# Starting the expert steps on 47 full row tiles beside the last five token tiles of an attention and mixture-of-experts kernel

## The chip, the core and the metric

The kernel runs on one core of a Trainium2 chip. The core has TensorE (PE: matrix products, with PEld its weight loads), VectorE (DVE), ScalarE (ACT), GpSimd (POOL) and SyncE (SP, which here only issues DMAs), each with its own instruction stream; they meet through semaphores alone. The metric is the device time of one execution in microseconds.

## What is computed

One transformer layer on x of 4 x 1024 tokens and 128 features, in float32: attention with 16 heads of 8 features, layer norm, a mixture of 8 experts of which each token takes two, layer norm.

```
x = layernorm(x + attention(x))             # softmax(q k^T / sqrt(8)) v, output projection
logits = x @ Wr + br                        # (4096, 8)
pr, idx = top_k(logits, 2);  w = softmax(pr)
for e in range(8):                          # cw is w at the two chosen experts, 0 elsewhere
    h = silu(x @ W1[e] + b1[e]) * (x @ W2[e] + b2[e])       # 512 wide
    y += (h @ W3[e] + b3[e]) * cw[:, e]
x = layernorm(x + y)
```

## The kernel before

The attention runs in eight macros `m` (half of the queries of one batch), each of four units `uu` (four heads) of eight key blocks `kt`. TensorE computes scores, a second set of score blocks for the row maxima (`max_block`), and the product with the values (`weigh`); ScalarE does the exponentials, VectorE the maxima.

Beside unit `uu` of macro `m` the engines finish token tile e = 4(m - 1) + uu, 128 tokens of the macro before. Its stages lie one `kt` apart, each engine doing its share at its place in the written order: GpSimd's `fetch`; TensorE's `epi_transpose`, `epi_back`, `epi_out`, `epi_x1T`, `epi_logits`, and `epi_ranks` in the unit after; VectorE's `normalise`, `residual`, `first_norm`, `route` and, in the unit after, `place`; ScalarE's copies `out_T` and `x1_T`; GpSimd's `deviation`, `number`, `keep_x1`, `choose`, `exponent` and `send`. `choose` makes the one-hot rows from which `epi_ranks` counts how many earlier tokens chose the same expert; `place` turns this into a row number, and `send` scatters the tile's 256 rows (two per token) into `x_disp` in HBM, where each expert has a region.

Tiles 28 to 31 have no macro after theirs. They are finished after the loop, stage by stage for all four at once (`each` on TensorE, `whole` on VectorE). VectorE then clears `pad_row` and builds the table `step_i`: which region and which expert each of the 71 steps takes (64 full tiles, and 7 more for partly filled ones). SyncE writes eight tiles of end rows (`pad_row`) behind each region's last row, waits for them and for all rows, and begins the loads.

An expert step `j` (slot `k` = j mod 6) takes 128 rows of one expert: SyncE's `load_step` reads region and expert into registers, and loads rows `x_s` and the expert's vector `wb` (W2 and the biases) into the slot; ScalarE copies W1 (`first_weights`) and applies silu; TensorE does `up(j)` (16 instructions of 128 x 128), `rows_T(j + 2)` (one transpose), `down(j - 1)` (8 instructions); VectorE does `hidden(j)`, the copy of the transposed rows, and `result(j - 1)`; GpSimd's `scatter(j - 1)` sends y to `y_disp`. `load_step(j)` waits for `result(j - 6)`. At the end SyncE loads all of y back, and the last layer norm runs in eight pieces.

A wait written as `hold` or `settle_apart` is a wait followed by an increment of a semaphore that nobody reads (`pool_passed`, `dve_passed`, `sp_passed`); a wait written as `settle` or `wait_ge` goes with the next instruction.

## Time and profile before

| | us |
|---|---|
| three runs: median (lowest to highest) | 1176.87 (1170.79 to 1178.53) |
| the profiled execution: its time, its span in the trace | 1173.42, 1171.7 |
| last product of the attention loop ends | 883.1 |
| first `up` of the experts starts | 927.9 |
| last scatter ends, end of span | 1140.5, 1171.7 |

The span is from the first to the last instruction in the trace; the time has 1.7 us around it. The rows below are from that one execution. Times in them count from the span's start. A releaser is what a wait ended on, as far as semaphore events show it; the busy time of TensorE is modelled, so that it says little by itself.

### The profile page before, as it was taken

To read this page: it belongs to the slowest core of one execution; us is meant where nothing else is said; L and a number is where in the kernel's file an instruction comes from. 1 tells how busy PE (TensorE), PEld (TensorE's weight loads), DVE (VectorE), ACT (ScalarE), POOL (GpSimd) and SP (SyncE) were. 2 spreads that over 40 slices of the span, in tenths; PEclk is the share of its full clock that TensorE was granted. 3 is DMA by queue.
4 is the path that set the end of the run, shared out by engine and by line. 5 is a ranking of instruction groups with operands and counts; after the bars stand their busy time and mean duration, and the time that the engine had idled before them with its cause. 6 is when DMAs were issued, how large, how long until landed. Compare 5 with 4: busy or idle time off the path is not lost.

```text
span 1171.7 us, 21335 instructions
## 1 busy us (share of the span) xinstructions
PE 1050.5 (90%) x6443; PEld 465.7 (40%) x6443; DVE 907.6 (77%) x2474; ACT 686.8 (59%) x1051; POOL 356.0 (30%) x752
## 2 busy tenths in 40 slices
PE   3689999999999999999999999999994399999970
PEld 1122223333333333333322232222222399999970
DVE  3678888888888888888888888888835366766655
ACT  2026666666666676666666666666682255555544
POOL 5001111333433333433323232222332233333333
PEclk8559999999999999999999999999997699999995
DMA  4861121223113121211213111111030344444425
GB/s 121 205 180 32 31 68 33 57 45 74 38 37 73 38 61 40 74 39 37 63 40 61 38 40 37 36 36 37 6 82 5 113 162 165 162 160 160 163 92 215
DMA packets 57548, 92.43 MB, mean 79 GB/s; under 512 B 12390, under 2 KB 34534, under 8 KB 55126
## 3 DMA queue, kind: packets, MB, share of 16 engines
q1 hardware_dynamic: 50492, 79.38, 24.5%
q0 software_dynamic: 4464, 9.45, 2.5%
q10 hardware_dynamic: 2480, 2.24, 0.7%
q8 instruction: 54, 0.88, 0.3%
q14 instruction: 58, 0.48, 0.1%
HBM read 48.68 MB, written 18.37 MB: 57 GB/s over the span
## 4 chain that ended last, share of the span: by engine, by line
PE 79%; DVE 9%; SPq 5%; DMA 4%; issue 3%; ACT 1%; POOL 0%; ACTq 0%; DVEq 0%; POOLq 0%
PE block_ps L389 23%; PE acc L414 21%; PE score L403 17%; PE score L564 7%; DVE block_max L758 5%; PE acc L572 2%; PE block_ps L572 2%; DMA q_mem<-wb 2%; SPq L349 1%; PE misc L422 1%; SPq L351 1%; PE misc L380 1%; SPq L348 1%; SPq L350 1%; DVE stats L1038 1%
## 5 line engine op out<-in xcount | busy, mean ns | idle before, releaser
L758 DVE TENSOR_REDUCE block_max<-block_ps 128x1 f32<-128x512 f32 x1024 | 666.1, 683 | 114.9 <-PE block_ps L389 109.8
L663 ACT ACTIVATE probs<-score 128x1024 f32<-128x1024 f32 x512 | 501.5, 1022 | 275.6 <-PE score L403 275.4
L414 PE MATMUL acc<-probs,v_grp 128*9 128x512 f32 x2048 | 268.5, 596 | 0.4 <-ACT probs L663 0.4
L389 PE MATMUL block_ps<-k_mem,q_mem 72*128 72x512 bf16 x512 | 202.9, 409 | 28.7 <-DMA k_mem<-k_dram 19.1
L389 PE MATMUL block_ps<-spare,q_mem 72*128 72x512 bf16 x512 | 190.4, 384 | 5.0
L403 PE MATMUL score<-q_mem,k_mem 75*128 75x512 bf16 x512 | 154.5, 383 | 0.0
L403 PE MATMUL score<-q_mem,spare 75*128 75x512 bf16 x512 | 151.5, 379 | 0.3 <-ACT probs L663 0.2
L389 PEld LDWEIGHTS block_ps<-k_mem,q_mem 72*128 72x128 bf16 x512 | 48.7, 99 | 229.4 <-DVE block_max L758 203.1
L389 PEld LDWEIGHTS block_ps<-spare,q_mem 72*128 72x128 bf16 x512 | 48.2, 98 | 200.2 <-DVE block_max L758 195.1
L564 PE MATMUL score<-xT_s,k_mem 128*128 128x128 f32 x952 | 120.2, 278 | 0.9 <-issue 0.4
L1244 POOL DMA_INDIRECT y_disp<-y_s,dest_s x71 | 67.6, 953 | 154.7 <-DVE y_s L1013 145.9
L564 PEld LDWEIGHTS score<-xT_s,k_mem 128*128 128x128 f32 x952 | 113.4, 194 | 2.6 <-issue 2.0
L691 ACT ACTIVATE probs<-score,k_mem 128x128 f32<-128x128 f32 x192 | 54.9, 369 | 70.4 <-PE score L564 70.4
L1000 DVE SCALAR_TENSOR_TENSOR probs<-score,k_mem,probs 128x128 f32<-128x128 f32 x192 | 54.1, 345 | 44.7 <-ACT probs L691 41.8
L1148 POOL DMA_INDIRECT x_disp<-xrow,pos_u x56 | 58.9, 1052 | 73.1 <-issue 73.1
L403 PEld LDWEIGHTS score<-q_mem,spare 75*128 75x128 bf16 x512 | 49.6, 99 | 40.7 <-ACT probs L663 6.4
L403 PEld LDWEIGHTS score<-q_mem,k_mem 75*128 75x128 bf16 x512 | 50.7, 99 | 37.6 <-issue 1.6
L414 PEld LDWEIGHTS acc<-probs,v_grp 128*9 128x9 f32 x2048 | 30.4, 88 | 75.4 <-issue 67.3
L1121 POOL CAST top_f<-top_i 128x2 f32<-128x2 uint32 x28 | 5.2, 184 | 173.2 <-DVE top_i L826 173.2
L686 ACT COPY k_mem<-w 128x512 f32 x71 | 44.9, 633 | 14.7 <-issue 14.7
L691 ACT ACTIVATE probs<-score,q_mem 128x128 f32<-128x128 f32 x92 | 26.3, 369 | 30.6 <-PE score L564 30.6
L1000 DVE SCALAR_TENSOR_TENSOR probs<-score,q_mem,probs 128x128 f32<-128x128 f32 x92 | 25.9, 344 | 20.5 <-ACT probs L691 20.5
(196 smaller groups left out, 973.1 us busy)
## 6 DMA issues: line engine op xcount, KB each, us to landing
k_mem<-wb SPq DMA_DIRECT2D x48, 324.0 KB
q_mem<-q_dram SPq DMA_DIRECT2D x32, 288.0 KB
k_mem<-k_dram SPq DMA_DIRECT2D x48, 192.0 KB
spare<-k_dram SPq DMA_DIRECT2D x48, 192.0 KB
q_mem<-wb SPq DMA_DIRECT2D x23, 324.0 KB, 2.5
x_s<-x_disp SPq DMA_DIRECT2D x71, 65.0 KB, 1.8
spare<-y_disp SPq DMA_DIRECT2D x8, 512.0 KB, 6.6
q_dram<-parts SPq DMA_DIRECT2D x18, 128.0 KB, 2.4
```

The source lines that it names most:

```text
L389: nc.tensor.matmul(block_ps[n][:, :], q_rows[slot][0:ROWS, q:q + P], k_rows[slot][0:ROWS, h, n * HALF:(n + 1) * HALF], start=True, stop=Tr ...
L403: ins = nc.tensor.matmul(score[pr][:, hh, :], k_rows[slot][:, h, kt * P:(kt + 1) * P], q_rows[slot][:, h * HALF:(h + 1) * HALF], start=Tru ...
L414: ins = nc.tensor.matmul(acc[32 * h:32 * h + VW, :], v_grp[slot][:, kt, h, :], probs[:, kt % 2, h, :], start=(kt == 0), stop=(kt == KT - 1 ...
L564: ins = nc.tensor.matmul(score[k % 2][:, n, c * P:(c + 1) * P], w, xT_s[:, k % 2, :], start=True, stop=True)
L572: ins = nc.tensor.matmul(yp[k % 2][:, 0:HID], hid_s[:, k % 2, c, :], w3[:, bass.ds(e, 1), c, :].rearrange("p e o -> p (e o)"), start=(c == ...
L663: nc.scalar.activation(probs[:, kt % 2, 2 * pr:2 * pr + 2, :], score[pr][:, :, :], ACT.Exp, scale=SCALE).then_inc(exp_done[pr], 1)
L686: nc.scalar.copy(w1_s[:, slot, :].unsqueeze(1), w1[:, bass.ds(e, 1), :]).then_inc(s["w1_ready"], 1)
L691: nc.scalar.activation(gate_s[:, k % 2, c, :], score[k % 2][:, 0, c * P:(c + 1) * P], ACT.Silu, bias=wb_s[k][:, DFF + c:DFF + c + 1]).then ...
L758: nc.vector.tensor_reduce(block_max[:, odd, i % 2, i // 2:i // 2 + 1], block_ps[i % 2][:, :], AX.X, ALU.max).then_inc(s["max_done"], 1)
L1000: nc.vector.scalar_tensor_tensor(out=hid_s[:, k % 2, c, :], in0=score[k % 2][:, 1, c * P:(c + 1) * P], scalar=wb_s[k][:, DFF + FC + c:DFF ...
L1148: nc.gpsimd.indirect_dma_start(out=x_disp[:, :], out_offset=bass.IndirectOffsetOnAxis(ap=pos_u[:, at + rr, k:k + 1], axis=0), in_=rows[:, ...
L1244: nc.gpsimd.indirect_dma_start(out=y_disp[:, :], out_offset=bass.IndirectOffsetOnAxis(ap=dest_s[:, k, 0:1], axis=0), in_=y_s[:, k, :], in_ ...
```

## The change

The work on the last tiles and the expert steps are put into one written order. The table is built twice. `early_table`, in the last unit of the last macro, counts the rows that tiles 0 to 26 have put into each region; 27 tiles give 54 row tiles, of which at most 7 are lost to the eight regions' partial ones, so 47 full tiles are there whatever the routing (`EARLY`). They become steps 0 to 46. `late_table` appends the other 24 steps once tile 31 is placed (steps 33 to 37). SyncE begins loads when tiles 0 to 26 have been sent. Tiles 28 to 31 go through their stages again with one step between stages (`tile_stage`, called at the end of each step by TensorE, VectorE and ScalarE, and ahead of `scatter(j)` by GpSimd); tile 27's `place` and `send` lie there too. The end rows are written by SyncE ahead of load 40 and waited for at load 47. The transposed rows go through one PSUM buffer in place of two, and slot 5's expert vector lies in the part of `x_all` that is read out. Every `hold` and `settle_apart` becomes a plain wait, and the three semaphores go.

```diff
@@ -36,6 +36,7 @@
 STEPS = T * TOPK // P + E - 1
+EARLY = (TILES - 5) * TOPK - E + 1
...
@@ -59,15 +60,6 @@
 
     def settle(self):
         self.eng.wait_ge(self.sem, self.at)
-
-    def settle_apart(self, passed):
-        hold(self.eng, self.sem, self.at, passed)
-
-
-def hold(eng, sem, value, passed):
-
-    eng.wait_ge(sem, value)
-    eng.sem_inc(passed, 1)
 
 
 def build(nc, x, xT, wqT, wkT, wvT, woT, s_q, s_k, s_v, s_o, b_q, b_k, b_v, b_o,
...
@@ -327,24 +322,35 @@
                 sp.wait_ge(v_ready[slot], 2 * MACROS)
             for e in range(E):
                 sp.dma_start(w3[:, e, :, :], W3[e].rearrange("(c f) o -> f c o", c=FC)).then_inc(s["ld_ffn"], 16)
-            sp.wait_ge(s["pad_steps"], 3)
-            for e in range(E):
-                row = sp.value_load(pad_i[0:1, e:e + 1], min_val=e * REGION, max_val=e * REGION + T)
-                sp.dma_start(x_disp[bass.ds(row, P), :], pad_row[:, e, :]).then_inc(s["pad_sent"], 16)
-
-
             for rr in range(4):
-                sp.wait_ge(row_sent[rr], TILES // 4 * TOPK * 16)
-            sp.wait_ge(s["pad_sent"], E * 16)
+                sp.wait_ge(row_sent[rr], (LAST // 4 - rr // 3) * TOPK * 16)
             sp.wait_ge(s["dump_sent"], 16)
+            sp.wait_ge(s["ld_ffn"], FFN_LOADS * 16)
+            sp.wait_ge(score_ready[1], (4 * MACROS - 2) * KT)
+            sp.wait_ge(s["tile_ready"], LAST)
             sp.wait_ge(s["table_ready"], 1)
 
-            sp.wait_ge(s["ld_ffn"], FFN_LOADS * 16)
+            def end_rows():
+
+                sp.wait_ge(s["pad_steps"], 3)
+                for e in range(E):
+                    row = sp.value_load(pad_i[0:1, e:e + 1], min_val=e * REGION, max_val=e * REGION + T)
+                    sp.dma_start(x_disp[bass.ds(row, P), :], pad_row[:, e, :]).then_inc(s["pad_sent"], 16)
+
+            def all_rows_there():
+                for rr in range(4):
+                    sp.wait_ge(row_sent[rr], TILES // 4 * TOPK * 16)
+                sp.wait_ge(s["pad_sent"], E * 16)
+                sp.wait_ge(s["table_ready"], 2)
 
             def load_step(j, k, first, last):
 
                 if not first:
                     sp.wait_ge(s["y_steps"], (j - SLOTS + 1) * 3 + 6)
+                if j == PLACED + 8:
+                    end_rows()
+                if j == EARLY:
+                    all_rows_there()
                 row = sp.value_load(step_i[0:1, 0, j:j + 1], min_val=0, max_val=X_ROWS - P)
                 e = sp.value_load(step_i[0:1, 1, j:j + 1], min_val=0, max_val=E - 1)
...
             def down(j, k, e):
+                if j == 0:
+                    pe.wait_ge(s["ctx_ready"], 4 * MACROS + 1)
                 pe.wait_ge(s["hid_steps"], (j + 1) * FC)
...
                     down(j - 1, (k - 1) % SLOTS, e)
+                tile_stage(j)
+
+            def tile_stage(j):
+
+                uu, kt = j // KT, j % KT
+                e = LAST + uu
+                if kt == 0 and uu <= 4:
+                    epi_ranks(e - 1, (uu - 1) % 4, misc, e)
+                if uu < 4:
+                    if kt == 2:
+                        pe.wait_ge(s["place_steps"], e * PLACE_STEPS + FREE)
+                    stage = {2: epi_transpose, 3: epi_back, 4: epi_out, 6: epi_x1T, 7: epi_logits}.get(kt)
+                    if stage:
+                        stage(e, uu, misc, *([e + 1] if stage is epi_back else []))
 
             pe.wait_ge(s["table_ready"], 1)
+            pe.wait_ge(s["ld_ffn"], FFN_LOADS * 16)
+            pe.wait_ge(s["max_done"], 4 * MACROS * MAX_BLOCKS + 2)
             rows_T(0, 0)
             rows_T(1, 1)
+            weigh(4 * MACROS - 1, KT - 1, 1)
+            pe.wait_ge(exp_done[0], 4 * MACROS * KT + 1)
+            pe.wait_ge(exp_done[1], 4 * MACROS * KT + 1)
             expert_steps(pe, step)
             down(STEPS - 1, LAST_STEPS - 1, pe.value_load(step_i[0:1, 1, STEPS - 1:STEPS], min_val=0, max_val=E - 1))
...
+                if j + 2 == EARLY:
+                    act.wait_ge(s["table_ready"], 2)
                 if not (last and k >= LAST_STEPS - 2):
                     first_weights(j + 2, k % 2)
+                uu, kt = j // KT, j % KT
+                if uu < 4 and kt == 3:
+                    out_T(LAST + uu, uu, misc)
+                if uu < 4 and kt == 6:
+                    x1_T(LAST + uu, uu, misc)
 
             act.wait_ge(s["ld_ffn"], FFN_LOADS * 16)
             act.wait_ge(s["table_ready"], 1)
             for slot in range(2):
                 first_weights(slot, slot)
+            keep_context(MACROS - 1, GROUPS - 1)
             expert_steps(act, step)
...
+            def early_table(part):
+
+                if part == 0:
+                    dve.wait_ge(s["place_steps"], (LAST - 1) * PLACE_STEPS + FREE)
+                    count_tiles(0)
+                elif part == 1:
+                    tb.did(nc.vector.tensor_copy(cum[:, 0, 4:4 + E], n_tiles[:, :]))
+                    tb.did(nc.vector.tensor_scalar(offset[:, 2, :], n_tiles[:, :], -float(P), float(REGION), ALU.mult, ALU.add))
+                    tb.settle()
...
+            def tile_stage(j):
+
+                uu, kt = j // KT, j % KT
+                e = LAST + uu
+                tile = [(e, uu, misc)]
+                if kt == 0 and uu <= 4:
+                    for part in range(3):
+                        place([(e - 1, (uu - 1) % 4, misc)], part)
+                if uu < 4:
+                    if kt == 1 and uu == 0:
+                        blank_rows()
+                    if kt == 2:
+                        for part in range(2):
+                            normalise(tile, part)
+                    if kt == 4:
+                        for part in range(3):
+                            residual(tile, part)
+                    if kt == 5:
+                        first_norm(e, uu, misc, False, e + 1)
+                    if kt == 7:
+                        for part in range(3):
+                            route(tile, part)
+                if j == PLACED:
+                    dve.wait_ge(s["place_steps"], TILES * PLACE_STEPS + FREE)
+                    pad.did(nc.vector.tensor_copy(pad_i[:, :], base[0:1, :]))
+                if PLACED < j <= PLACED + 5:
+                    late_table(j - PLACED - 1)
...
             exponent(LAST - 1, 3)
-            send(LAST - 1, 3, LAST)
-            hold(pool, s["ln_steps"], TILES * LN_STEPS, s["pool_passed"])
...
+
+            def tile_stage(j):
+
+                uu, kt = j // KT, j % KT
+                e = LAST + uu
+                if kt == 0 and uu < 4:
+                    fetch(e, uu)
+                if kt == 0 and uu <= 4:
+                    send(e - 1, (uu - 1) % 4, e)
+                if uu < 4:
+                    if kt == 4:
+                        deviation([(e, uu)])
+                    if kt == 5:
+                        number(e, uu)
+                        keep_x1(e, uu)
+                    if kt == 7:
+                        choose(e, uu)
+                        exponent(e, uu)
 
             def scatter(j, k):
-                hold(pool, s["y_steps"], (j + 1) * 3 + 6, s["pool_passed"])
+                pool.wait_ge(s["y_steps"], (j + 1) * 3 + 6)
                 nc.gpsimd.indirect_dma_start(
                     out=y_disp[:, :], out_offset=bass.IndirectOffsetOnAxis(ap=dest_s[:, k, 0:1], axis=0),
                     in_=y_s[:, k, :], in_offset=None).then_inc(y_sent[k], 16)
 
             for j in range(STEPS):
+                tile_stage(j)
                 scatter(j, j % Y_SLOTS)
...
```

On TensorE, at the end of the attention loop: `acc` takes the product with the values, `misc` the stages of a tile, `score` and `block_ps` are PSUM banks. Before:

```order
L440 MATMUL misc<-router,x1T 128x8 [waits x1T_out]
L414 MATMUL acc<-probs,v_grp1 9x512 [waits exp_done1,exp_done0]
L414 MATMUL acc<-probs,v_grp1 9x512 x3
L446 MATMUL misc<-chosen,before 128x8 [waits choose_steps]
L447 MATMUL misc<-chosen,ones 128x8
L422 MATMUL score0<-ident,ctx_t 128x128 [waits place_steps,ctx_ready,tile_ready,exp_done1,exp_done0]
```

Now:

```order
L446 MATMUL misc<-router,x1T 128x8 [waits x1T_out]
L542 MATMUL block_ps0<-ident,x_s 128x128 [waits step_in0,max_done,xsT_out,ld_ffn,table_ready]
L542 MATMUL block_ps0<-ident,x_s 128x128 [waits xsT_out,step_in1]
L420 MATMUL acc<-probs,v_grp1 9x512 [waits exp_done1,exp_done0]
L420 MATMUL acc<-probs,v_grp1 9x512 x3
L550 MATMUL score0<-xT_s,k_mem0 128x128 [waits w1_ready,xsT_out,exp_done1,exp_done0]
L550 MATMUL score0<-xT_s,k_mem0 128x128 x7
L542 MATMUL block_ps0<-ident,x_s 128x128 [waits xsT_out,step_in2]
L452 MATMUL misc<-chosen,before 128x8 [waits choose_steps]
L453 MATMUL misc<-chosen,ones 128x8
```

The transposes of the first two row tiles stand ahead of the last product with the values, the first `up` behind it, and the ranks of tile 27 behind that; before, the stages of four tiles came next.

On GpSimd, after the loop (x_disp takes a tile's rows, y_disp a step's). Before, from tile 27's second scatter on; three more pairs of scatters follow, and then the steps' 71 in a row:

```order
L1148 DMA x_disp<-xrow,pos_u 34816x130
L1234 TENSOR_SCALAR rstd<-mv 128x4 [waits ln_steps]
L1236 TENSOR_TENSOR rstd<-rstd,pows 128x4 [waits pool_ln]
L1140 COPY q_mem1<-tok_no 128x2 x4
L1148 DMA x_disp<-q_mem1,pos_u 34816x130 [waits place_steps,numbered,x1_kept]
L1148 DMA x_disp<-q_mem1,pos_u 34816x130
```

Now, from the first scatters on:

```order
L1291 DMA y_disp<-y_s,dest_s 10240x128 [waits y_steps] x4
L1145 TENSOR_SCALAR rstd<-mv 128x1 [waits ln_steps]
L1148 TENSOR_TENSOR rstd<-rstd,pows 128x1 [waits pool_ln]
L1291 DMA y_disp<-y_s,dest_s 10240x128 [waits y_steps]
L1178 COPY xrow<-tok_no 128x2 [waits x1_done]
L1153 COPY xrow<-xrow 128x128 [waits x1_done]
L1291 DMA y_disp<-y_s,dest_s 10240x128 [waits y_steps] x2
L1159 CAST top_f<-top_i 128x2 [waits route_steps]
L1162 TENSOR_SCALAR onehot<-expert_no,top_f 128x8 [waits choose_steps]
L1162 TENSOR_SCALAR onehot<-expert_no,top_f 128x8
L1164 TENSOR_TENSOR chosen<-onehot 128x8 [waits choose_steps]
```

The tile's stages now stand between scatters: `choose` (top_f, onehot, chosen) of a tile is queued behind two scatters, and its rows are sent ahead of the next ones.

On SyncE, where the end rows (pad_i) are written. Before, their last one and the first load:

```order
L332 TENSOR_LOAD pad_i
L332 ISA x2
L333 ISA
L333 DMA x_disp<-q_mem0 128x130
L348 TENSOR_LOAD step_i [waits pad_sent,dump_sent,row_sent3,table_ready,row_sent2,ld_ffn,row_sent1,row_sent0]
L348 ISA x2
L349 TENSOR_LOAD step_i
L349 ISA x2
L350 ISA
L350 DMA x_s<-x_disp 128x130
L351 ISA
L351 DMA k_mem0<-wb 128x648
```

Now, after load 39:

```order
L355 ISA x2
L356 ISA
L356 DMA x_s<-x_disp 128x130
L357 ISA
L357 DMA k_mem1<-wb 128x648
L337 TENSOR_LOAD pad_i [waits pad_steps,y_steps]
L337 ISA x2
L338 ISA
L338 DMA x_disp<-q_mem0 128x130
L337 TENSOR_LOAD pad_i
```

The eight writes stood ahead of all loads, and now stand between loads 39 and 40; what follows the last of them waits for nothing but its registers.

## Rows read from the trace of the kernel before

**Rows 1.** Busy time by stretch: stretch, us, engines' busy us (instructions), granted clock, DMA share, GB/s
```profile
885.00:928.00 43.00, 9.11 (x51) 7.58 (x52) 21.96 (x134) 5.33 (x16) 12.69 (x16) 0.60 0.15 48
928.00:1033.00 105.00, 101.67 (x876) 99.76 (x876) 67.58 (x278) 57.72 (x175) 31.45 (x33) 0.99 0.46 160
1033.00:1138.00 105.00, 102.75 (x900) 101.02 (x898) 69.77 (x288) 58.35 (x178) 34.30 (x36) 1.00 0.43 149
```

**Rows 2.** Timeline from the last attention product on: start, us, engine, line, operation, [idle <-releaser]
```profile
882.03 1.05 PE L414 MATMUL acc<-probs,v_grp 128*9 128x512 f32 x8 [0.39 <-ACT probs L663]
...
909.70 8.74 SPq L333 DMA_DIRECT2D x_disp<-q_mem  x8
...
914.52 0.18 DVE L985 TENSOR_SCALAR step_i<-step_e 1x71 int32<-1x71 f32 x1
...
916.13 1.27 ACT L686 COPY k_mem<-w 128x512 f32 x2 [14.67 <-issue]
...
917.42 1.28 ACT L691 ACT_TABLE_LOAD   x1
921.73 0.37 SPq L350 DMA_DIRECT2D x_s<-x_disp  x1
...
927.89 3.37 PE L564 MATMUL score<-xT_s,k_mem 128*128 128x128 f32 x16
...
931.25 2.02 PE L564 MATMUL score<-xT_s,k_mem 128*128 128x128 f32 x16
```

**Rows 3.** Timeline of an expert step late in the phase, and the last step's up product
```profile
1120.42 1.86 PEld L564 LDWEIGHTS score<-xT_s,k_mem 128*128 128x128 f32 x16
...
1123.21 1.87 PEld L564 LDWEIGHTS score<-xT_s,k_mem 128*128 128x128 f32 x16
...
1124.13 0.35 DVE L1013 SCALAR_TENSOR_TENSOR y_s<-y_t,x_s 128x128 f32<-128x128 f32 x1
...
1125.28 0.95 POOL L1244 DMA_INDIRECT y_disp<-y_s,dest_s  x1 [1.87 <-DVE y_s L1013]
1125.31 1.13 DVE L1000 SCALAR_TENSOR_TENSOR probs<-score,k_mem,probs 128x128 f32<-128x128 f32 x4 [0.82 <-ACT probs L691]
...
1133.54 1.06 PE L564 MATMUL score<-xT_s,k_mem 128*128 128x128 f32 x8
```

**Rows 4.** Timeline, SyncE's loads of two steps and one row transpose
```profile
1121.41 0.34 SPq L350 DMA_DIRECT2D x_s<-x_disp  x1
...
1124.11 0.34 SPq L350 DMA_DIRECT2D x_s<-x_disp  x1
...
1125.10 0.27 PE L556 MATMUL block_ps<-ident,x_s 128*128 128x128 f32 x1
```

**Rows 5.** Waits of SyncE in the expert phase: us in total, times, longest us
```profile
SPq L348 <- DVE y_s L1013: 13.8, 33, 0.9
```

**Rows 6.** Landing time of the expert-vector load, line 351
```profile
DMA to landing us min/median/max: 2.4/2.5/5.1
```

**Rows 7.** Register loads before the eight end rows: ns min/median/max, first and last start
```profile
L332 SPq TENSOR_LOAD <-pad_i x8: 266/277/485, 908.7 to 917.4; - x8
```

**Rows 8.** Groups by line, the weight loads of `epi_transpose` in the loop: busy us, mean ns
```profile
L422 PEld LDWEIGHTS misc<-ident,ctx_t 128*128 128x128 f32 x103 | 12.8, 140 | 2.2 <-issue 0.9
```

**Rows 9.** Timeline of GpSimd in the last macro, first and last instruction of `choose`
```profile
864.77 0.18 POOL L1121 CAST top_f<-top_i 128x2 f32<-128x2 uint32 x1 [4.18 <-DVE top_i L826]
...
865.96 0.20 POOL L1126 TENSOR_TENSOR chosen<-onehot 128x8 bf16<-128x8 f32 x1 [0.18 <-POOL onehot L1124]
```

**Rows 10.** Timeline, a GpSimd copy in the last macro
```profile
867.45 0.61 POOL L1099 COPY ctx_t<-spare 128x512 f32<-128x512 f32 x1
```

**Rows 11.** VectorE's reduce of line 846 in 640 to 885 us: ns min/median/max
```profile
L846 DVE CUSTOM_DVE_ANT_0 pos_x<-onehot,pos_e x22: 156/162/618, 646.0 to 884.9; 128x8 f32<-128x8 f32 x22
```

**Rows 12.** Timeline of the loop: the last cut of a maximum, and its transpose on TensorE
```profile
501.86 0.22 POOL L1178 TENSOR_TENSOR max_cut<-row_max,max_cut 128x16 bf16<-128x16 f32 x1 [0.18 <-POOL max_cut L1176]
...
505.32 0.24 PE L396 MATMUL misc<-ident_b,max_cut 128*48 128x128 bf16 x1
```

More of the change, by code:

```diff
@@ L232, in build @@
         LAST = 4 * (MACROS - LAG)
-        last_tiles = [(LAST + rr, rr, score[rr // 2][:, rr % 2, :]) for rr in range(4)]
+        PLACED = 4 * KT
         def expert_steps(eng, step):
@@ L529, in _ @@
             macro_loops(pe, macro)
[L530 to L551 removed]
+            xp = block_ps[0][:, 0:P]
             yp = [acc, block_ps[1]]
@@ L856, in place @@
                         st.did(nc.vector.tensor_copy(pos_u[:, at + rr, :], pos_f[:, rr, :]))
-            def whole(stage, tiles, *args):
-                for part in range(2 if stage is normalise else 3):
-                    stage(tiles, part, *args)
             for it in range(2):
@@ L912, in run @@
                             between(kt, n, uu, u, e, p, has_next, proj, epi, first, m, opening)
-            macro_loops(dve, run)
-            whole(route, [(LAST - 1, 3, misc)])
-            whole(place, [(LAST - 1, 3, misc)])
-            def choose(tiles):
-                st = Steps(dve, s["choose_steps"], tiles[0][0] * CHOOSE_STEPS)
-                dve.wait_ge(s["route_steps"], (tiles[-1][0] + 1) * ROUTE_STEPS)
-                for e, rr, bank in tiles:
-                    st.did(nc.vector.tensor_copy(top_f[:, rr, :], top_i[:, rr, 0:TOPK]))
-                st.settle()
-                for e, rr, bank in tiles:
-                    for k in range(TOPK):
-                        st.did(nc.vector.tensor_scalar(onehot[:, rr, k, :], expert_no[:, :], top_f[:, rr, k:k + 1], None, ALU.is_equal))
-                st.settle()
-                for e, rr, bank in tiles:
-                    st.did(nc.vector.tensor_tensor(chosen[:, rr, :], onehot[:, rr, 0, :], onehot[:, rr, 1, :], ALU.add))
@@ L932, in fetches @@
-            def fetches(tiles):
-                for e, rr, bank in tiles:
-                    fetch(e, rr)
-            def first_norms(tiles, first, rows):
-                for e, rr, bank in tiles:
-                    first_norm(e, rr, bank, first, tiles[-1][0] + 1, rows)
-            fetches(last_tiles)
-            whole(normalise, last_tiles)
-            whole(residual, last_tiles)
-            first_norms(last_tiles, True, xrow_last)
-            whole(route, last_tiles)
-            choose(last_tiles)
@@ L985, in _, with add_up @@
-            tb.did(nc.vector.tensor_scalar(step_i[:, 1, :], step_e[:, 0, :], float(E - 1), None, ALU.min))
-            tb.settle()
-            dve.sem_inc(s["table_ready"], 1)
-            xp = [misc, block_ps[0]]
+            tb = Steps(dve, s["table_steps"], 2)
+            def add_up():
+                for n in range(3):
+                    tb.did(nc.vector.tensor_tensor(cum[:, n + 1, 4:4 + E], cum[:, n, 4:4 + E], cum[:, n, 4 - 2 ** n:4 - 2 ** n + E], ALU.add))
+                    tb.settle()
@@ new lines, in count_tiles @@
+            def count_tiles(more):
+                tb.did(nc.vector.tensor_tensor(ends[:, :], base[0:1, :], region0[0:1, :], ALU.subtract))
+                tb.settle()
+                tb.did(nc.vector.tensor_scalar(cnt_i[:, 0, :], ends[:, :], float(more), None, ALU.add))
+                tb.settle()
+                tb.did(nc.vector.tensor_scalar(cnt_i[:, 1, :], cnt_i[:, 0, :], 7, None, ALU.logical_shift_right))
+                tb.settle()
+                tb.did(nc.vector.tensor_copy(n_tiles[:, :], cnt_i[:, 1, :]))
+                tb.settle()
@@ L1026, in _ @@
             rows_T(1, 1)
+            for part in range(3):
+                route([(LAST - 1, 3, misc)], part)
             expert_steps(dve, step)
```

226 lines of the change are left out of this document (106 added, 120 removed).

## The prediction, made before the changed kernel ran

> **What bounds the kernel now.** I read the busy time by stretch first [rows 1]. In both halves of the expert phase TensorE is busy for 98% of the time at the full granted clock; between 885 and 928 us it is busy for 9.11 of 43 us at a granted clock of 0.60, a mixture of its two levels, 1.2 and 2.4 GHz. So the kernel is two full stretches with a hole between them. The timeline of the hole [rows 2] says what fills it: the last attention product ends at 883.1, the step table is complete at 914.7, eight writes of end rows are issued until 918.4, the first expert load at 921.7, and the first `up` starts at 927.89. It is one chain through all engines, in which each waits for another. The hole is 44 us wide, and all that the expert steps lack in it is their table and rows.
>
> Behind it, one step sets the pace [rows 3]: weight loads of two successive `up` start at 1120.42 and 1123.21, so a step is 2.79 us of TensorE without a gap. Counted from the first of these, VectorE has finished a result at +4.06 and stands for 0.8 us until the next step's gates are there; GpSimd's scatter ends at +5.81. SyncE is nearly as full: it issues row loads at 1121.41 and 1124.11, 2.70 us apart [rows 4]. It still waited 33 times for a result to free a slot, 13.8 us in all [rows 5], so it is often as far ahead as six slots let it.
>
> **The change part by part.** All sums are against the profiled execution, 1173.42 us.
>
> (a) The start. The last product starts at 882.03 and now has two row transposes ahead of it, with a VectorE copy between them: about 0.8 us, so it ends near 883.9. ScalarE's last exponential ends there too (it released that product); from the finished table to the end of the first W1 copy ScalarE took 914.7 to 916.8 [rows 2], 2.1 us, so W1 is there at about 884 as well. First `up` at 883.9 in place of 927.89: -44.0. For this the loads must be there. The early table's parts lie in VectorE's idle time of the last unit; at 0.18 us an operation [rows 2] I count 2 us of them before `normalise` and 3 us behind it, ready about 874. By the spacing of [rows 2] (table to first row load, without the end rows, about 1.5 us, and a 2.7 us spacing after) the rows of step 0 land near 879 and those of step 2 near 884.5. That is in time by 2 us.
>
> (b) Losses inside the phase. The last `up` begins at 1133.54 [rows 3], 205.65 us after the first; 70 steps at 2.79 are 195.3. The phase thus lost 10.35 us: a start at the lower clock (the first `up` took 3.37 us, the second 2.02 [rows 2]) and loads that came late. A vector load lands in 2.5 us, at worst 5.1 [rows 6]. Now ScalarE's table load of 1.28 us [rows 2] moves behind two W1 copies and the last context copy, which I put at 0.7 us for the first steps; the late loads cost less while steps are stretched by (c) and (d), and I keep 4 us. That is 4.7 for 10.35: -5.6, bounds 0 and -8.
>
> (c) TensorE's own share of the stages. Per tile twelve weight loads with their products. In the full step [rows 3] 25 of them take 2.79 us, 0.112 each: 12 x 0.112 = 1.3; four tiles, and 0.2 for tile 27's ranks: +5.4. If each costs the 0.140 of [rows 8], 6.9.
>
> (d) A wait at the ranks. In step 8uu + 7 VectorE does `route`, four or five small operations, behind its result, at +4.06 to about +4.8. GpSimd has `choose` queued behind the scatter of the step before last, which ends at +5.81. From its start to the end of `chosen` it takes 1.4 us in the loop (864.77 to 866.16) with two held waits [rows 9], so 1.2 to 1.4 and ready at about +7.1. TensorE reaches `epi_ranks` at the end of the next step, 2 x 2.79 + 0.2 = +5.8. It waits 1.35 us, with `up` of the step after queued behind it, four times: +5.4. The bounds are 0 (if `choose` gets in ahead of the scatter, as a late result would allow) and 10. `place`, `send` and the scatter behind them are late in turn by 1 to 2 us; scatters have two steps of room, since three y slots rotate, so this costs nothing unless the lag lasts three steps. The other stages are a step apart, 2.8 us, and in the loop one `kt`, less than that; I count no wait there.
>
> (e) The end rows. SyncE's eight register loads and writes ran from 908.7 to 918.4 [rows 2, 7], 9.7 us, and now stand ahead of load 40. How much of it do loads in advance hide? A load may begin when its slot's result is done: 1124.48 for a result, and the rows are wanted two steps after 1125.10 [rows 3, 4], at 1130.7, which is 6.2 us. The load itself needs 1.7 us of register loads (the 2.70 less two issues of about 0.5), 0.5 for the row load, and 2.5 to land: 4.7. So 1.5 us are hidden, and TensorE stands for 8.2 us, after which it starts at the lower clock, as it did at 927.89: 3.37 for 2.02, 1.35 more. +9.5. If SyncE were a step further ahead than I think it would be 5; if it lags, 11.
>
> (f) Plain waits. In the loop, a held wait on GpSimd costs up to 0.18 us of latency (the bracket in [rows 12]). Whom does that keep waiting? The last cut of a maximum starts at 501.86 and is read by TensorE at 505.32, so 3 us of cover; the other stages are a `kt` apart too. I take 0 for the loop; the loss side is excluded since an instruction goes and none comes, and the gain is bounded by 28 tiles x 0.1 = 3. In the last eight sums VectorE and GpSimd are each other's only work: about 0.1 in each, -0.8.
>
> Here I weigh a rule against the rows. When GpSimd copied a tile's context [rows 10], the reduce that VectorE ran beside it took 618 ns against a median of 162 [rows 11]. The Trainium skill, "SBUF — State Buffer", section "Who interferes with whom", says that VectorE and GpSimd share a pair of ports under an exclusive lock, so that the second of two such operations waits for the first to end; the row agrees, with one collision in 22. By the rule, the stages that GpSimd does beside expert steps would hold up VectorE; in my sum they fall into its spare time, and the second rival is what happens if they don't.
>
> Sum: -44.0 - 5.6 + 5.4 + 5.4 + 9.5 - 0.8 = -30.1, or 1143.3. The profiled run lies 3.5 us below the median of the three and inside their spread; I say 1144.
>
> **Rivals.** (1) *The end rows are hidden.* If loads run so far ahead that 9.7 us of SyncE fit in, (e) falls away: 1134. For it: six slots, and SyncE would start two or three steps ahead of TensorE. Against: the waits of [rows 5] say that it is at the limit of slots already, and that limit is worth 1.5 us.
>
> (2) *The stages stretch the steps.* Per tile GpSimd issues twelve operations and two sends. If each of the twelve delays one VectorE operation by the 0.46 us seen in [rows 11], that is 5.5 us a tile. VectorE stands for 0.82 us in a step until the next gates are there [rows 3], 6.6 in eight, and its own stages take about 24 x 0.162 = 3.9. The overshoot is 2.8 a tile, 11 in all, and the loss moves on to TensorE through `hidden`: 1154. Against: collisions have to be met, and in 22 only one was.
>
> (3) *A round trip at each stage makes it slower than before.* TensorE has six more places per tile where it takes what another engine made in the step before, 24 in all. Should each miss as the ranks do, by 1.35 us, that adds 32 us and eats the gain: 1175.5; should each cost a whole step, 67 us: 1210. It decides from 1.25 us a place. Against: in the loop these same stages are a `kt` apart, which is shorter than a step.
>
> (4) *The loads can't start early*, since the table or tile 26's rows come late; every us beyond 2 counts once, and 10 would give 1151.
>
> **How the numbers follow.** Forecast (1138 to 1150): 0.59; rival 1: 0.14; rival 2: 0.19; rival 4: 0.04; rival 3: 0.03; the rest 0.01. To hold 8 in 10, the range takes in the first rival and most of the second: 1132 to 1157. A measurement of this kernel tells about 1%, 12 us, from no change: faster 0.94, the same 0.03, slower 0.03.
>
> **What would show it.** The first `up` at 884 (a). Between steps 8, 16, 24 and 32, an idle time of TensorE of 1.3 us that ends on `chosen` (d). One idle time of about 8 us that ends on the load of step 40, with eight writes ahead of it on SyncE and a low clock behind (e). From the first to the last `up` 195.3 + 4.7 + 5.4 + 5.4 + 9.5 = 220 us. Idle times of TensorE at `tile_ready`, `norm_steps` or `x1_done`, or many long VectorE operations between steps 0 and 32, would make me wrong.

## The result, and the profile after

The changed kernel took **1140.99 us** (median of four runs, 1140.06 to 1141.38); the kernel before, on the same chip, 1175.45 us (four runs, 1170.79 to 1178.53). The ratio is 0.971, with a 95% interval of 0.967 to 0.974. The forecast was 1144, in a range of 1132 to 1157. The profiled execution took 1140.91 us with a span of 1139.2 us, 32.5 us less than the 1171.7 of before.

The hole of [rows 1, 2] is gone. This is the timeline of TensorE at the same place (start, us, engine and line, operation, tiles, count, and in brackets the idle time before it with its releaser); L420 is the last product of the loop, L542 the row transpose, L550 `up`, L452 the ranks, L560 `down`:

```profile
883.02 0.31 PE L542 MATMUL block_ps<-ident,x_s 128*128 128x128 f32 x1
883.80 0.30 PE L542 MATMUL block_ps<-ident,x_s 128*128 128x128 f32 x1 [0.47 <-DVE xT_s L1029]
884.03 1.05 PE L420 MATMUL acc<-probs,v_grp 128*9 128x512 f32 x8
885.01 2.05 PE L550 MATMUL score<-xT_s,k_mem 128*128 128x128 f32 x16
```

The first `up` starts 1 us after the start of the last product, where before it was 46 us, and it takes 2.05 us where [rows 2] had 3.37. Then the phase loses some time that it did not lose before. The list of TensorE's waits between 880 and 1105 us (releaser, us in total, times, longest) is short. Its first three lines, of five:

```profile
PE block_ps L542 <- DMA q_mem<-wb: 6.1, 1, 6.1
PE score L550 <- issue: 2.2, 4, 0.5
PE misc L452 <- POOL chosen L1164: 2.0, 4, 0.5
```

The other two are further waits ahead of row transposes (L542), 0.9 us together; nothing stands there for `tile_ready`, `norm_steps` or `x1_done`. The second and third line belong together; here they are at step 8, first TensorE and then GpSimd, whose L1291 is the scatter and L1159 to L1164 the choice:

```profile
910.40 1.06 PE L560 MATMUL block_ps<-w,probs 128*128 x8
911.95 0.18 PE L452 MATMUL misc<-chosen,before 128*128 128x8 bf16 x1 [0.49 <-POOL chosen L1164]
911.98 0.17 PE L453 MATMUL misc<-chosen,ones 128*128 128x8 bf16 x1
912.69 2.02 PE L550 MATMUL score<-xT_s,k_mem 128*128 128x128 f32 x16 [0.54 <-issue]
```

```profile
909.73 0.96 POOL L1291 DMA_INDIRECT y_disp<-y_s,dest_s  x1 [1.90 <-DVE y_s L1048]
910.69 0.19 POOL L1159 CAST top_f<-top_i 128x2 f32<-128x2 uint32 x1
910.99 0.61 POOL L1162 TENSOR_SCALAR onehot<-expert_no,top_f 128x8 f32<-128x8 f32 x2
911.68 0.20 POOL L1164 TENSOR_TENSOR chosen<-onehot 128x8 bf16<-128x8 f32 x1
```

The choice does start the moment the scatter ends, 910.69, and TensorE waits for its end. The first line of the list is the end rows. SyncE's queue (L356 row load, L357 vector load, L338 the eight writes), and TensorE behind it:

```profile
996.20 0.34 SPq L356 DMA_DIRECT2D x_s<-x_disp  x1
996.69 0.51 SPq L357 DMA_DIRECT2D k_mem<-wb  x1
998.46 8.04 SPq L338 DMA_DIRECT2D x_disp<-q_mem  x8
1007.82 0.35 SPq L356 DMA_DIRECT2D x_s<-x_disp  x1
```

```profile
1002.68 2.02 PE L550 MATMUL score<-xT_s,k_mem 128*128 128x128 f32 x16
1010.82 0.47 PE L542 MATMUL block_ps<-ident,x_s 128*128 128x128 f32 x1 [6.12 <-DMA q_mem<-wb]
1011.09 2.01 PE L560 MATMUL block_ps<-w,probs 128*128 x8
1012.89 2.99 PE L550 MATMUL score<-xT_s,k_mem 128*128 128x128 f32 x16
```

Two row loads stand 11.62 us apart, where [rows 4] has 2.70, and a `down` that takes 1.06 us elsewhere takes 2.01 behind the idle time. The granted clock shows this. The columns are the stretch, its length, busy us of PE, PEld, DVE, ACT and POOL, the granted clock, DMA share and GB/s:

```profile
1010.00:1013.00 3.00, 2.18 (x10) 2.16 (x11) 0.29 (x1) 0.00 (x0) 0.00 (x0) 0.50 0.48 172
1013.00:1016.00 3.00, 3.00 (x20) 3.00 (x20) 0.79 (x4) 1.16 (x5) 0.96 (x1) 0.66 0.43 152
1016.00:1019.00 3.00, 3.00 (x29) 3.00 (x29) 2.15 (x10) 1.71 (x6) 0.84 (x1) 1.00 0.44 146
```

0.50 is the lower of the two levels, 1.2 GHz, and from 1016 us on the full one is back.

**The phase, step by step.** The distance from the first `up` matmul of a step to that of the next, read from TensorE's timeline in each run, sorts the losses. An undisturbed step is 2.79 us. In the changed kernel:

| steps | distances, us | over 2.79 each |
|---|---|---|
| 8, 16, 24, 32 (ranks) | 4.27 each | 5.9 |
| the other steps from 0 to 36 | 2.31 to 3.30 | 4.7 |
| 37, 38, 39 (end rows) | 3.79, 10.21, 3.82 | 9.45 |
| 40 to 69 | 2.75 to 3.21 | 2.6 |
| first to last `up` | 218.03 (before: 205.65) | 22.7 |

Steps 40 to 47 take 22.32 us, eight times 2.79, so that neither the one PSUM buffer for the transposed rows nor the moved vector of slot 5 costs a full step anything.

### The profile page after: what moved, and what is told of

Read it like the earlier page. It is cut to its first block, busy times and chain, and to the rows that moved or that the text cites. A ratio compares the mean times of both kernels' runs of the same rounds, so it can differ in the third digit from the quotient of the medians.

```text
span 1139.2 us, 20652 instructions
## 1 busy us (share of the span) xinstructions
PE 1050.0 (92%) x6443; PEld 465.9 (41%) x6443; DVE 908.0 (80%) x2466; ACT 685.6 (60%) x1046; POOL 371.6 (33%) x794
## 3 DMA queue, kind: packets, MB, share of 16 engines
q0 software_dynamic: 4464, 9.45, 2.6%
q10 hardware_dynamic: 2480, 2.24, 0.7%
## 4 chain that ended last, share of the span: by engine, by line
PE 84%; DVE 9%; DMA 2%; issue 2%; SPq 1%; ACT 1%; POOL 1%; ACTq 0%; DVEq 0%
PE block_ps L395 24%; PE acc L420 22%; PE score L409 17%; PE score L550 10%; DVE block_max L759 5%; PE acc L560 2%; PE block_ps L560 2%; PE misc L428 1%; PE misc L386 1%; PE misc L437 1%; PE block_ps L542 1%; DVE stats L1076 1%; DVE probs L1035 1%; DMA spare<-in_xT 1%; DMA k_mem<-k_dram 1%
## 5 line engine op out<-in xcount | busy, mean ns | idle before, releaser
L420 PE MATMUL acc<-probs,v_grp 128*9 128x512 f32 x2048 | 268.6, 596 | 0.0
L550 PE MATMUL score<-xT_s,k_mem 128*128 128x128 f32 x952 | 120.5, 278 | 2.5 <-issue 2.2
L550 PEld LDWEIGHTS score<-xT_s,k_mem 128*128 128x128 f32 x952 | 113.0, 193 | 5.3 <-issue 4.4
L1291 POOL DMA_INDIRECT y_disp<-y_s,dest_s x71 | 69.3, 976 | 120.6 <-DVE y_s L1048 115.9
L1186 POOL DMA_INDIRECT x_disp<-xrow,pos_u x64 | 66.2, 1035 | 66.7 <-DVE pos_u L854 56.1
L1035 DVE SCALAR_TENSOR_TENSOR probs<-score,k_mem,probs 128x128 f32<-128x128 f32 x192 | 54.1, 345 | 38.3 <-ACT probs L682 35.3
L1159 POOL CAST top_f<-top_i 128x2 f32<-128x2 uint32 x32 | 5.9, 185 | 174.8 <-DVE top_i L827 174.8
L420 PEld LDWEIGHTS acc<-probs,v_grp 128*9 128x9 f32 x2048 | 30.4, 88 | 75.2 <-issue 66.9
L1145 POOL TENSOR_SCALAR rstd<-mv 128x1 f32<-128x1 f32 x32 | 7.8, 244 | 104.8 <-DVE mv L803 104.5
L1210 POOL CAST max_cut<-row_max 128x16 bf16<-128x16 f32 x32 | 6.3, 196 | 103.7 <-DVE row_max L765 103.7
```

What stands on the lines that cost most here:

```text
L420: ins = nc.tensor.matmul(acc[32 * h:32 * h + VW, :], v_grp[slot][:, kt, h, :], probs[:, kt % 2, h, :], start=(kt == 0), stop=(kt == KT - 1 ...
L550: ins = nc.tensor.matmul(score[k % 2][:, n, c * P:(c + 1) * P], w, xT_s[:, k % 2, :], start=True, stop=True)
L1035: nc.vector.scalar_tensor_tensor(out=hid_s[:, k % 2, c, :], in0=score[k % 2][:, 1, c * P:(c + 1) * P], scalar=wb_s[k][:, DFF + FC + c:DFF ...
L1186: nc.gpsimd.indirect_dma_start(out=x_disp[:, :], out_offset=bass.IndirectOffsetOnAxis(ap=pos_u[:, at + rr, k:k + 1], axis=0), in_=rows[:, ...
L1291: nc.gpsimd.indirect_dma_start(out=y_disp[:, :], out_offset=bass.IndirectOffsetOnAxis(ap=dest_s[:, k, 0:1], axis=0), in_=y_s[:, k, :], in_ ...
```

## Experiments

Each was timed against the kernel before on the same chip and has a profile. Runs of the kernel before differ by some 0.6% among themselves, so a term of 1 to 5 us is read from the steps' distances, and the ratio only has to agree.

### The ranks a step later

```diff
-                if kt == 0 and uu <= 4:
+                if kt == 1 and uu <= 4:
                     epi_ranks(e - 1, (uu - 1) % 4, misc, e)
```
and the same for `place` on VectorE and `send` on GpSimd; `pad_i` and the late table move on by a step.

> The ranks, the placing and the sending of each of the last five tiles stand one expert step later (kt 1 in place of kt 0); the end rows' addresses and the late table follow one step later too. Theory (term d: a wait of TensorE for GpSimd's choice): the four idle times that end on chosen (0.49 us each) and the 0.54 us without a releaser behind each are gone; the steps that took 4.27 us come down to about 2.8, the next ones rise from 2.87 to about 3.1 by the rank products themselves: 4 x 1.2 = 5 us, about 1136. Rival: the lateness only moves to the placing, whose result the next tile's transposes wait for one step earlier than now; an idle time then shows at place_steps and the kernel stays at 1141.

Measured: 1134.22 us (ratio 0.969, 0.965 to 0.972). Steps 8, 16, 24 and 32 take 2.87 us and the ones behind them 2.84 to 2.85. In the timeline of TensorE nothing waits:

```profile
912.10 1.06 PE L560 MATMUL acc<-w,probs 128*128 x8
913.00 0.17 PE L452 MATMUL misc<-chosen,before 128*128 128x8 bf16 x1
913.03 0.17 PE L453 MATMUL misc<-chosen,ones 128*128 128x8 bf16 x1
913.05 1.14 PE L550 MATMUL score<-xT_s,k_mem 128*128 128x128 f32 x8
```

The wait is gone and not moved; each of the four cost 4.27 - 2.87 = 1.40 us, 5.6 in all. The products themselves cost less than 0.1 us (2.84 for 2.79), where I had expected 0.2. The ratio alone could not have told it: in this run the stall at the end rows was 0.9 us longer (steps 37 to 39: 18.68 us against 17.82).

### The expert's number read ahead of the ranks

```diff
+                if j + 1 < STEPS:
+                    chosen_e[j + 1] = pe.value_load(step_i[0:1, 1, j:j + 1], min_val=0, max_val=E - 1)
                 tile_stage(j)
```
with the read at the start of the step left out, and the wait for the late table moved with it.

> TensorE reads the expert number of the next step's down before the ranks' wait and not behind it; nothing else moves. Theory: the 0.54 us without a releaser behind each wait for chosen is this register read, which stands in TensorE's instruction queue behind the wait and can't run ahead as in other steps; without it 4 x 0.54 = 2.2 us go, about 1139, and the 0.49 us on chosen stay or grow by as much as the read took. Rival: the 0.54 us is how TensorE starts again after any wait; then it stays, and so does the time of 1141.

Measured: 1138.71 us (0.972, 0.969 to 0.975, beside the run above). Steps 8, 16, 24 and 32 take 3.63 to 3.64 us, 0.64 less; the wait stays and the idle time behind it goes:

```profile
910.01 0.18 PE L452 MATMUL misc<-chosen,before 128*128 128x8 bf16 x1 [0.50 <-POOL chosen L1167]
910.05 0.17 PE L453 MATMUL misc<-chosen,ones 128*128 128x8 bf16 x1
910.12 2.02 PE L550 MATMUL score<-xT_s,k_mem 128*128 128x128 f32 x16
```

So of the 1.40 us only 0.5 are the wait itself. 0.64 are a register read, which costs nothing in other steps (those behind it, 17 to 23, keep their lengths to 0.01 us) and here stood in the queue behind the wait. No run says what the remaining 0.26 us are.

### The end rows from GpSimd, one a step

```diff
-                if j == PLACED + 8:
-                    end_rows()
...
+                if PLACED + 1 < j <= PLACED + 1 + E:
+                    end_row(j - PLACED - 2)
```
`end_row` is one turn of the loop in `end_rows`, on GpSimd's queue behind the scatter.

> The eight end rows are written from GpSimd's queue, one behind each scatter of steps 34 to 41, and not by SyncE ahead of load 40. Theory (term e: SyncE's 9.4 us are what TensorE waits for): the idle time of 6.1 us before step 38's transpose goes, and the low clock behind it; steps 37 to 39, which took 3.79, 10.21 and 3.82 us, come to 2.8 each, 9.4 us less, about 1131.5. Rival 1 (the end rows were hidden and the idle time has another cause, a late landing): no change, 1141. Rival 2: the register read and the write on GpSimd, perhaps 1 to 2 us each, hold up its scatters by more than the room of 2.79 - 0.95 us a step, and steps 34 to 41 stretch: 1133 to 1138.

Measured: 1135.79 us (0.970, 0.966 to 0.974, same chip). Steps 37 to 39 take 2.79 us each, as the theory has it. But not all of that came out at the end: steps 43 to 45 now take 3.53, 2.86 and 5.46. The row loads of SyncE and the last end row on GpSimd:

```profile
1014.57 0.34 SPq L347 DMA_DIRECT2D x_s<-x_disp  x1
1015.05 0.50 SPq L348 DMA_DIRECT2D q_mem<-wb  x1
1021.49 0.34 SPq L347 DMA_DIRECT2D x_s<-x_disp  x1
```

```profile
1018.12 0.57 POOL L1289 DMA_DIRECT2D x_disp<-q_mem  x1 [1.63 <-issue]
```

The last load is number 47, which waits for all end rows (`all_rows_there`), and the eighth one is issued at 1018.12. SyncE's waits from 980 to 1025 us name it (L336 is the wait for the end rows):

```profile
SPq L336 <- DMA x_disp<-q_mem: 4.4, 1, 4.4
```

I had not counted this wait, as in the changed kernel SyncE has written the rows before it comes to load 47. Steps 40 to 47 took 3.55 us more (25.87 against 22.32). Some 2.7 of these are step 45, whose transpose takes load 47; the 0.8 us of steps 43 and 44 come before it and have another cause, which stays open.

### The end rows on SyncE, spread over eight loads

```diff
-                if j == PLACED + 8:
-                    end_rows()
+                if PLACED + 7 <= j < PLACED + 7 + E:
+                    end_row(j - PLACED - 7)
```

> SyncE writes the eight end rows one at a time, one ahead of each of loads 39 to 46, and not all ahead of load 40. Theory: what costs is SyncE's time, of which a step has 2.70 of 2.79 us taken already; eight times 1.2 us less the lead of 1.5 and the 0.09 a step is some 7.5 us of idle time, in pieces of 1 us or less; if the clock holds in them, the 1 to 2 us at the low clock are saved: 1139 to 1140. Rival: what costs is the burst; pieces of 1.2 us each fit into the lead that the slots allow, and nearly all of 9.4 us goes: about 1132.

Measured: 1136.33 us (0.970, 0.967 to 0.974, same chip). Steps 37 to 42 took 3.91, 3.46, 3.49, 3.56, 5.66 and 4.27 us, 7.6 over 2.79 each where the burst cost 9.45 in the changed kernel. The theory had 7.5, as idle times of 1 us or less. The size came out and the make-up did not: TensorE's waits for loads are 3.0 us, the longest 2.24, and the clock did not hold (windows as above):

```profile
999.00:1012.00 13.00, 12.01 (x91) 10.51 (x89) 8.62 (x35) 6.43 (x20) 3.95 (x4) 1.00 0.45 156
1012.00:1016.00 4.00, 2.20 (x18) 1.86 (x16) 1.83 (x7) 1.65 (x5) 0.96 (x1) 1.00 0.45 145
1016.00:1020.00 4.00, 3.56 (x19) 3.48 (x20) 0.99 (x4) 0.12 (x1) 0.92 (x1) 0.68 0.39 130
```

```profile
1005.12 2.02 PE L549 MATMUL score<-xT_s,k_mem 128*128 128x128 f32 x16
...
1016.44 0.33 PE L541 MATMUL block_ps<-ident,x_s 128*128 128x128 f32 x1 [2.24 <-DMA k_mem<-wb]
1016.64 1.40 PE L559 MATMUL acc<-w,probs 128*128 x8
1017.83 3.43 PE L549 MATMUL score<-xT_s,k_mem 128*128 128x128 f32 x16
```

The clock stays full through the short pauses, and an `up` takes 2.02 us; after the 2.24 us of idle time it falls, and an `up` takes 3.43. Since it falls once in both runs, the low clock is not what sets them apart. SyncE's time points the right way: with a write between them, row loads stand 3.50 us apart (1004.31, 1007.81, 1011.31), 0.80 more than 2.70, and the burst took 8.9 us for eight, 1.1 each. What costs is SyncE's time; the burst adds some 2 us.

### Plain waits alone

```diff
-    def settle_apart(self, passed):
-        hold(self.eng, self.sem, self.at, passed)
...
-                hold(pool, s["y_steps"], (j + 1) * 3 + 6, s["pool_passed"])
+                pool.wait_ge(s["y_steps"], (j + 1) * 3 + 6)
```
and so for every held wait, in the kernel before.

> The kernel before with plain waits in place of all the waits held apart, and nothing else of the change. Theory (term f): in the last eight sums each pass from VectorE to GpSimd and back is shorter, 2.30 to 2.19 us a sum, 0.9 us in all, and with the last scatter some 1 to 2 us from the last up to the end; the attention loop stays as long: about 1174 beside 1175.5, not to be told from 1 in the ratio, but read from the profile. Rival: the loop is latency bound somewhere on GpSimd and gives up to 3 us more: 1171. Rival on the other side: the loop of the changed kernel ended 1.5 us later than before's, and plain waits are what made it longer: the loop's last product 1.5 us later, 1176.

Measured: 1170.25 us, median of ten runs; ratio 0.9989, 0.9973 to 1.0005. From the last `up` to the end of the span it is 36.9 us where before has 38.2. Two `pow` operations of GpSimd in the last sums, with the pauses ahead of them, here and in the kernel before:

```profile
1149.00 1.45 POOL L1244 TENSOR_TENSOR sum_scale<-sum_scale,pows 128x4 f32<-128x4 f32 x1 [0.69 <-DVE sum_scale L1034]
1151.20 1.45 POOL L1244 TENSOR_TENSOR sum_scale<-sum_scale,pows 128x4 f32<-128x4 f32 x1 [0.74 <-DVE sum_scale L1034]
```

```profile
1152.50 1.35 POOL L1253 TENSOR_TENSOR sum_scale<-sum_scale,pows 128x4 f32<-128x4 f32 x1 [0.95 <-DVE sum_scale L1043]
1154.80 1.35 POOL L1253 TENSOR_TENSOR sum_scale<-sum_scale,pows 128x4 f32<-128x4 f32 x1 [0.95 <-DVE sum_scale L1043]
```

One sum behind the other is 2.19 us here and 2.30 there; over the seven distances of eight sums this makes 0.8 us. The loop's length tells nothing: the transposes of tile 27 begin at 870.05 us in before, at 871.06 here, and between 869.76 and 871.93 in the first eight runs with the change. The 1.5 us by which they came later in the changed kernel's profile lie within that spread.

### The early table, sooner and later

```diff
-                    table_part = {(2, 1): 0, (2, 2): 1, (4, 1): 2, (4, 2): 3, (4, 3): 4}.get(at)
+                    table_part = {(2, 1): 0, (2, 2): 1, (2, 3): 2, (3, 2): 3, (3, 3): 4}.get(at)
```
and, in the second run, the fourth part left in its place and the last at `(6, 3)`.

> The last three parts of the early table run one key tile earlier in the last unit, right behind the first two. Theory: TensorE's second row transpose ended on its load (0.64 us late), and the first steps run at the pace of SyncE's loads; loads that start about 1.5 us earlier let the first up start 0.3 to 0.8 us earlier and the first eight steps run about 0.5 us shorter: 1140. Rival (the start is set by the last product and ScalarE's last exponentials alone): no change. The other side: the table's operations now delay normalise of tile 27, on which TensorE's loop waits, by about 1 us: 1142.

> The last part of the early table runs about two key tiles later in the last unit, so that it is ready 3 to 4.5 us later. Theory (no slack is left at the start): row transposes, first up and all that follows are 3 to 4 us later, each us of delay costs one: about 1144.5. Rival: the loads have the 2 us of slack that the prediction counted, and only what goes beyond counts: 1142.5.

Measured: sooner 1140.97 us (0.974, 0.973 to 0.976), later 1146.06 us (0.978, 0.977 to 0.980), on one chip. Counted from the transposes of tile 27, the first row load came 5.73 us later in the changed kernel, 5.17 in the first and 9.73 in the second run; the first `up` 13.43, 13.43 and 17.86. Loads 0.56 us sooner bring nothing: loads are not what the start waits for. Loads 4.0 us later cost 4.43 us at the first `up`, and the waits are the two row transposes':

```profile
884.81 0.30 PE L542 MATMUL block_ps<-ident,x_s 128*128 128x128 f32 x1 [1.51 <-DMA k_mem<-wb]
887.33 0.48 PE L542 MATMUL block_ps<-ident,x_s 128*128 128x128 f32 x1 [2.22 <-DMA k_mem<-wb]
887.74 1.90 PE L420 MATMUL acc<-probs,v_grp 128*9 128x512 f32 x8
```

The two waits make 3.7 us, of which 0.47 was there already, so the slack was 4.0 - 3.3 = 0.7 us; the rest of the 4.43 is mostly the last product at the lower clock (1.90 us for 1.05), and the first `up` follows at it too (3.34 for 2.05). Between my two expectations (no slack: 3 to 4 us; 2 us of slack: 1.5) the first was nearer.

### More copies on GpSimd beside the steps

```diff
+                if isinstance(e, int) and e >= LAST:
+                    for again in range(3):
+                        st.did(nc.gpsimd.tensor_copy(ctx_t[:, rr, :, :], ctx_all[:, bass.ds(m % 2, 1), :, rr * P:(rr + 1) * P].rearrange("p a g t -> p (a g) t")))
+                        st.settle()
```

> GpSimd copies each of the last four tiles' contexts three times more, into the same place (0.62 us a copy, 1.9 us a tile) beside the expert steps; nothing else moves. Theory: VectorE's operations beside the copies get longer (as its conversion of positions did, 0.87 us in place of 0.15), but lie in its spare time, and the later scatters in that of the y slots; TensorE's steps keep their length within 0.3 us a tile: 1141 to 1142. Rival 2 of the prediction (the shared ports stretch the steps): each copy takes at least 0.6 us from VectorE, and the loss moves on to TensorE: 4 x 1 to 2 us, 1145 to 1149.

Measured: 1139.15 us (0.973, 0.971 to 0.974, same chip as the tables). Steps 16 to 23 and 24 to 31 take 24.88 and 24.89 us, in the changed kernel 24.89 and 24.88 (steps 8 to 15: 25.53 for 25.20, with one load that came late). VectorE did feel the copies. Its groups between 890 and 985 us (busy us, mean ns, idle time before), first here, then in the changed kernel; L1048 makes the result from two tiles in SBUF, L1035 reads `score` from PSUM:

```profile
L1035 DVE SCALAR_TENSOR_TENSOR probs<-score,k_mem,probs 128x128 f32<-128x128 f32 x83 | 23.4, 344 | 10.8 <-ACT probs L682 10.8
L1048 DVE SCALAR_TENSOR_TENSOR y_s<-y_t,x_s 128x128 f32<-128x128 f32 x31 | 12.2, 395 | 1.1
```

```profile
L1035 DVE SCALAR_TENSOR_TENSOR probs<-score,k_mem,probs 128x128 f32<-128x128 f32 x84 | 23.6, 345 | 12.2 <-ACT probs L682 11.3 <-PE score L550 0.9
L1048 DVE SCALAR_TENSOR_TENSOR y_s<-y_t,x_s 128x128 f32<-128x128 f32 x31 | 10.9, 352 | 1.1
```

L1048 lost 1.3 us to the copies, and VectorE's idle time ahead of the gates fell from 12.2 to 10.8 us.

### Both losses mended

The change again, then the end rows in pairs, then these with the ranks a step later, on one chip:

```diff
+                if PLACED + 2 <= j < PLACED + 2 + E // 2:
+                    for e in range(2):
+                        end_row(2 * (j - PLACED - 2) + e)
```

> The changed kernel, unchanged, on the same chip as the two runs beside it, so that these can be set against it. 0.971 of the kernel before, as in its first measurement; steps 37 to 39 together 17 to 18 us, the steps of the ranks 4.27 us.

> The eight end rows from GpSimd's queue in pairs behind the scatters of steps 34 to 37, where the run with one at a time ended so late that load 47 waited for the last of them. Theory (what remained there was this wait alone): no idle time ahead of load 47, steps 37 to 39 stay at 2.8 us each, steps 40 to 47 come from 25.9 down to about 22.5: 9 us less than the changed kernel's. Rival: two register reads and writes a step, 1.5 to 2 us each, hold up GpSimd's scatters beyond the three slots of results, and steps 34 to 40 stretch by 3 us or more.

> Ranks, placing and sending a step later, and the end rows in pairs from GpSimd's queue. Theory (the two losses stand apart): 5.4 and 9 us less than the changed kernel, 14.4 in all, 1.2% of its time: 0.958 to 0.960 of the kernel before; first to last up about 204 us. Rival: with TensorE faster, SyncE's loads (2.70 us a step) become the bound and more of them land late; half of the 14 us comes back as waits for loads, 0.965.

Measured: 1142.12 us (0.972, 0.969 to 0.976) for the change again, 1132.80 us (0.965, 0.961 to 0.968) with pairs, and **1127.27 us (0.960, 0.957 to 0.963)** with both. The pairs give 9.3 us; load 47 no longer waits (steps 40 to 47: 22.31 us), and one late load makes step 37 0.8 us longer. Both give 14.9 us, where 14.4 were expected, and first to last `up` is 204.6 us, where 204 were expected. TensorE's waits from 880 to 1100 us in this last kernel:

```profile
PE block_ps L533 <- DMA k_mem<-wb: 0.8, 2, 0.4
PE block_ps L533 <- DVE xT_s L1020: 0.5, 1, 0.5
PE acc L551 <- DVE probs L1026: 0.4, 1, 0.4
```

The phase is now as long as before the change (205.65), with four tiles' stages inside it.

In the change run again, with an idle time of 7.16 us at the end rows and late loads in other places, first to last `up` was 219.2 us beside 218.0. In the seven profiled runs in which SyncE writes the end rows ahead of load 40, steps 37 to 39 took 17.2 to 19.0 us, 8.8 to 10.7 over three times 2.79: these sizes move by 1 to 2 us from run to run.

## Why the prediction was right

| term | predicted | in the profiled run |
|---|---|---|
| (a) start | -44.0 | 885.01 - 927.89 = -42.9; -44.4 from the same point of the loop |
| (b) losses in the phase | -5.6 | 2.8 - 10.35 = -7.6 |
| (c) stages on TensorE | +5.4 | 4 x 1.23 = +4.9 |
| (d) wait at the ranks | +5.4 | 4 x 1.40 = +5.6 |
| (e) end rows | +9.5 | +9.45 |
| (f) tail | -0.8 | 36.2 - 38.2 = -2.0 |
| sum | -30.1 | -32.5 |

(c) is the 23.55 us of steps 16 to 23 without the wait (the ranks a step later), less eight times 2.79. (b) is what is left of 22.7 us.

**(a)** held, and its reason did, in part. First `up` followed the last product as worked out. The slack of 2 us of the loads was mis-sized: it was 0.7. I had looked at the rows of steps 0 and 2 and passed over those of step 1, which are issued 2.8 us behind the first and are wanted 0.8 us behind them. Had the table been 2 us later, the sum would have been short by more than 1 us.

**(b)** went further towards its lower bound. I had kept 0.7 us for ScalarE's table load in the first steps and 4 us of late loads. The first eight steps took 23.41 us, 1.1 over eight times 2.79, which is no more than their stages; nearly all of the 2.8 us that are left lies in steps 40 to 69 (2.6).

**(d)** had the right place, the right cause and the right sum, and one part of it was missing. I predicted an idle time of 1.3 us that ends on `chosen`; that was 0.49 us, mainly because the choice was there 0.7 us sooner than worked out (911.88, or 6.4 us from the step's start at 905.49, for +7.1). Some 0.5 us of this are a plain wait that (d) left out: the scatter ahead of the choice now starts 0.63 us behind the start of its result (909.73 and 909.10), and the held one of [rows 3] started 1.15 us behind (1125.28 and 1124.13). The register read behind the wait, 0.54 to 0.64 us, was in no term. That the two errors cancel is luck.

**(e)** likewise: 8.2 us of idle time and 1.35 us of low clock were predicted, and 6.12 and 0.40 us of idle time were seen. SyncE took 8.9 us for the end rows, not 9.7, and hid 2.8 of them, not 1.5. Of the remaining 2.9 us of 9.45, some 2.2 are operations at the lower clock behind the long pause: the transpose 0.47 us for 0.27, `down` 2.01 for 1.06, `up` 2.99 for 1.95. I had priced the clock by the first `up` of before alone. The other 0.7 us lie around the pause of 0.40 us in step 37, and no run takes them apart. That 9.45 meets 9.5 so closely is luck too, as the same term is 8.8 to 10.7 in the seven runs.

**(f)** was right for the sums (0.8 us). The last scatter also starts sooner, 0.63 us behind the start of the last result and not 1.14; the plain waits alone show the same 0.63. The other 0.6 us come after the last shift, and nothing here tells why.

**The rivals.** The first (end rows hidden) falls with the run that moves them off SyncE. The second was real and harmless: VectorE's conversion of positions took 0.87 us in place of 0.16 in the three tiles where GpSimd fetched beside it, but no step was longer for it, nor with three times more copies. On the rule that was weighed, the Trainium skill, "SBUF — State Buffer", section "Who interferes with whom", says further that a VectorE instruction with two inputs in SBUF meets GpSimd's reads, and one with a single such input outside the two-port modes does not. The trace agrees: L1048 went from 352 to 395 ns in the mean and L1035 stayed at 344 to 345. The third rival needed 1.25 us at each of 24 further places, and none of them shows a wait. The fourth did not come about, but stood closer than its chance of 0.04 says.

## What to carry to other kernels

When work is moved into a stream that is already full, look for every place where its engine must wait within the stream, and price what is queued behind that wait, register reads included; then move the consumer by one step, which here cost nothing. Bookkeeping transfers with register addresses belong on a queue with spare time, early enough that their own reader does not wait. When a sum comes out right, check its terms: here two of them, (d) and (e), were each right by two errors.

## What the runs showed of the hardware that was not expected

- A register read of TensorE that is free in a running step costs 0.54 to 0.64 us behind a semaphore wait (the idle time there, and what a step of the ranks gained with the read ahead of the wait).
- Pauses of TensorE of up to 0.53 us, one a step for four steps, left the granted clock at 1.00; it fell to the lower level after one of 2.24 us and after one of 6.12 us. The fall cost more than I had priced, some 2.2 of the 9.45 us at the end rows and not 1.35.
- A scatter of GpSimd behind a plain wait starts 0.5 us sooner than behind a held one (0.63 us behind the start of the result for 1.14, in the run with plain waits alone).
- Eight writes with register addresses took SyncE about 9 us (11.62 between two loads less 2.70); on GpSimd the writes of a pair start 0.9 to 1.3 us apart (the two runs with pairs).
